# Thirty turns of the identity on TensorE ahead of the first block sums

### What does this kernel compute?

```python
h = tok(log_dt, Lambda, x, 1024)                  # complex exponentials: the "mixer"
h = concatenate([h, txt], axis=1)                 # 16 x (128 + 77) rows of 1024
h = h + attn0(layernorm(h), weight, mask)         # see below
h = h + ffn0(layernorm(h), ...)                   # quantised gate, up and down, inner width 512
h = h + attn1(layernorm(h), mask, weight, bias)
h = h + ffn1(layernorm(h), ...)                   # NF4 codes unpacked, inner width 2752, low rank added

def attn0(data, weight, mask):                    # blocks of 32 x 32
    block_mask = mask.reshape(nb, 32, kb, 32).sum(axis=(1, 3)) > 0
    return einsum('bsk,nk->bsn', data, weight * repeat(block_mask))
```

### What does the change do?

Before its first task TensorE waits for the two tables and then turns the 128x128 float32 identity 30 times into the PSUM tile `pR`, chunk by chunk. Nothing reads these results, and the first real turn of a tile overwrites them. The wait is one that TensorE's first turn of a tile has too.

```diff
@@ -126,6 +126,7 @@
 PIECES = [(t, q) for t in range(TILES) for q in range(1 if t == NARROW else 4)]
 LATE = 26 * P
 OFF_POOL = 5
+WARM_TURNS = 30
 
 
 PLACE = {
@@ -1282,6 +1283,9 @@
                         last = mm(o[:, half], qiT[:, k], wd[:, k, HALF * half:HALF * (half + 1)], start=(k == 0), stop=(k == FC - 1))
                 last.then_inc(down_done, 1)
 
+            pe.wait_ge(tables, 16 * 2)
+            for k in range(WARM_TURNS):
+                nc.tensor.transpose(pR[:, k % KC], ident32[:], ident32[:])
             in_places({
                 "sum_blocks": sum_blocks, "mixer_half": mixer_half, "turn_hs": turn_hs,
                 "turn_rows0": turn_rows(0), "turn_rows2": turn_rows(2), "turn_rows3": turn_rows(3),
```

### What does the profiler show before the change?

The page is one execution under the profiler, slowest core; times in us unless marked ns, Lnnn a source line. Parts: engine busy times, 40 slices in busy tenths (PEclk is TensorE's granted clock), DMA queues, the critical chain, the costliest instruction groups (busy, mean ns, idle before and its releaser), DMA issues.

```text
span 447.4 us, 4969 instructions; the slowest of 8 cores (438.3 to 447.4 us)
## 1 busy us (share of the span) xinstructions
PE 408.0 (91%) x1718; PEld 218.8 (49%) x1718; DVE 333.6 (75%) x499; ACT 293.1 (66%) x360; POOL 183.8 (41%) x126
## 2 busy tenths in 40 slices
PE   0397998699988999979999999999999999999995
PEld 0245653445444544735555555555445555555552
DVE  7979666266887766789999999878999999930000
ACT  4894699263354453588999899878999898710000
POOL 1300156277856643303645445434545463540000
PEclk9998999699999999989999999999999999999999
DMA  7999949990044121299989977766999998200000
GB/s 198 335 342 339 274 96 180 213 352 3 2 123 160 47 69 28 59 223 212 219 210 237 243 209 205 186 174 187 225 213 213 216 239 194 71 20 0 18 20 20
DMA packets 23009, 73.55 MB, mean 164 GB/s; under 512 B 3613, under 2 KB 5149, under 8 KB 22599
## 3 DMA queue, kind: packets, MB, share of 16 engines
q1 hardware_dynamic: 22119, 69.67, 59.0%
q0 software_dynamic: 432, 3.15, 4.3%
q10 hardware_dynamic: 432, 0.41, 0.3%
HBM read 74.68 MB, written 1.68 MB: 171 GB/s over the span
## 4 chain that ended last, share of the span: by engine, by line
PE 74%; DVE 8%; DMA 7%; POOL 4%; ACT 4%; issue 2%; SPq 0%; DVEq 0%; POOLq 0%
PE acc L1562 27%; PE acc L1516 26%; PE ly_pO L1247 9%; DMA w_gu<-in_wu 5%; PE ly_pO L1243 3%; PE ly_pO L1272 2%; DMA w_attn<-in_am 2%; DVE ly_st L864 1%; PE acc L1538 1%; PE ly_pO L686 1%; PE ly_pR L1176 1%; POOL ly_xsg L1114 1%; POOL ly_xsu L1115 1%; PE ly_pO L1282 1%; DVE nf_work L345 1%
## 5 line engine op out<-in xcount | busy, mean ns | idle before, releaser
L331 ACT ACTIVATE nf_work<-nf_work,ident_offs 128x1024 f32<-128x1024 f32 (+1 forms) x129 | 130.1, 1061 | 13.4 <-DVE nf_work L345 12.2
L345 DVE SCALAR_TENSOR_TENSOR nf_work<-nf_codes,nf_work 128x1024 f32<-128x1024 int32 (+1 forms) x114 | 126.6, 1165 | 0.2 <-ACT nf_work L331 0.2
L1516 PE MATMUL acc<-w_gu,w_attn 128*128 128x410 f32 x240 | 87.0, 519 | 0.0
L1516 PEld LDWEIGHTS acc<-w_gu,w_attn 128*128 128x128 f32 x240 | 45.4, 192 | 37.1 <-issue 37.1
L1562 PE MATMUL acc<-nf_x,un_pool 128*128 128x410 f32 x176 | 61.5, 508 | 0.0
L1562 PE MATMUL acc<-nf_x,w_attn 128*128 128x410 f32 x176 | 61.0, 507 | 0.0
L366 POOL TENSOR_TENSOR w_attn<-w_attn,un_pool 128x1024 f32<-128x1024 f32 x16 | 38.7, 2419 | 52.5 <-DVE w_attn L345 52.5
L1247 PE MATMUL ly_pO<-w_attn,ly_xnt 128*128 128x512 f32 x128 | 56.6, 595 | 0.3 <-ACT ly_xnt L1028 0.3
L1562 PEld LDWEIGHTS acc<-nf_x,un_pool 128*128 128x128 f32 x176 | 33.2, 189 | 28.0 <-issue 27.2
L1562 PEld LDWEIGHTS acc<-nf_x,w_attn 128*128 128x128 f32 x176 | 33.4, 190 | 27.3 <-issue 27.3
L331 ACT ACTIVATE nf_work<-nf_codes,ident_offs 128x1024 f32<-128x1024 int32 (+1 forms) x38 | 41.6, 1095 | 1.2 <-DVE w_attn L345 0.4
(11 more groups left out here) (199 smaller groups left out, 551.6 us busy)
## 6 DMA issues: line engine op xcount, KB each, us to landing
nf_codes<-in_codes SPq DMA_DIRECT2D x30, 512.0 KB, 7.5
un_pool<-in_absmax SPq DMA_DIRECT2D x48, 256.0 KB, 6.3
w_attn<-in_am SPq DMA_DIRECT2D x16, 512.0 KB, 17.5
w_attn<-in_aw SPq DMA_DIRECT2D x16, 512.0 KB, 15.5
nf_absmax<-in_absmax SPq DMA_DIRECT2D x28, 256.0 KB, 7.0
w_attn<-in_codes SPq DMA_DIRECT2D x6, 512.0 KB, 6.5
nf_codes<-in_codes SPq DMA_DIRECT2D x8, 384.0 KB, 6.4
un_pool<-in_absmax SPq DMA_DIRECT2D x10, 192.0 KB, 6.7
```

The costliest lines, as they stand in the source:

```text
L331: nc.scalar.activation(work[:, 0:n], (codes if i == 0 else work)[:, 0:n], ACT.Prelu, scale=scale, bias=offs[:, i:i + 1], alpha=leak).then_ ...
L345: nc.vector.scalar_tensor_tensor(out=(slots[u % len(slots)] if last else work)[:, 0:n], in0=codes[:, 0:n], scalar=offset, in1=work[:, 0:n] ...
L1516: last = mm(y, w[:, k * P:(k + 1) * P], xt[:, k], start=(k == 0 and (not odd or u == 1)), stop=(k == KC - 1 and odd))
```

### How long did it take before?

| | before |
|---|---|
| time, median of 2 runs | 448.16 us |
| the profiled execution: its time | 449.19 us |
| its span, slowest core (core 3) | 447.4 us |
| spans of the eight cores | 438.3 to 447.4 us |
| mean granted clock of the cores | 0.983 to 0.998 |
| TensorE busy | 408.0 us (91%) |
| VectorE busy | 333.6 us (75%) |
| ScalarE busy | 293.1 us (66%) |
| GpSimd busy | 183.8 us (41%) |

### Faster or slower?

The kernel now needs 0.51% less time.

| | before | with the 30 turns |
|---|---|---|
| time, median | 449.5 us (42 runs) | 447.69 us (43 runs) |
| ratio to before | | 0.9949, 95% interval 0.9933 to 0.9965 |
| spans of the eight cores, profiled execution | 438.3 to 447.4 us | 440.6 to 446.9 us |
| TensorE busy on the slowest core | 408.0 us | 412.6 us |
| mean granted clock of the cores | 0.983 to 0.998 | 0.972 to 0.980 |

The kernel became about 0.5% faster, 2.3 us of 449.5 us (449.5 x 0.0051). The two runs that stood ahead of the prediction, 448.16 us, lay at the lower end of what before takes. The spread of the cores narrowed: the slowest came down by 0.5 us in these two profiles and the fastest went up by 2.3 us. The time is that of the slowest core, so the gain itself is read from the 42 and 43 runs and not from these two.

The account below looks back on a forecast made before the run. The prediction took TensorE not to be the limit where the change acts, only behind the feed-forward weights' load; 2.5 us at about one in four gave 0.6 us off 448.16 us, or 447.5 us, range 445.2 to 448.9 us.

Parts of the forecast that it names:

- TensorE is idle until about 17 us: Kernel start: TensorE does nothing until 17.02 us, ScalarE releases its first block sums, so the turns delay nothing.
- The estimate that they take at most 7.3 us: Before the first block sum: thirty turns at 0.24 us apiece, begun near 8.2 us, end by 15.5 us.
- the clock would mostly be down again when the projection starts: Between last turn and projection at 23.56 us: 8 us with about 4 us of TensorE work, so the clock mostly drops.
- TensorE's clock at the first projection is what the turns can move: Projection at 23.56 us: the turns remove no work and can move only TensorE's clock, for about 2.5 us at most.
- VectorE's two waits of 0.50 and 2.03 us: Behind TensorE: VectorE idle for block sums; its chain leads over the mixer to the load of the feed-forward weights.
- 2.5 us at most, weighed at one in four, 0.6 us: Whole kernel: the most to be had, about 2.5 us, weighed at about one in four, gives 0.6 us off.
- The way to a slower kernel that the prediction named: Mixer products: shifted clock phase slows them on more cores (4.97 us against 3.70 us); kernel ends 1.3 us later.

Follow-up runs that it names:

- five wide products: The kernel before with 5 products of the identity by itself, 512 columns wide, in place of the 30 turns; 473.39 us beside 470.12 to 471.98 us of before.

### Why was the prediction right in the time and wrong in its reason?

The main cause of the measured 0.5% (0.9949 of before, 0.9933 to 0.9965) is not the work of the 30 turns but the 60 instructions that they put into TensorE's stream, which change the order of two loads. With 60 semaphore instructions in place of the turns, and no work in the array, the kernel took 0.9945 of before (0.9910 to 0.9980). With TensorE left alone and one 512 KB load issued 1.04 us later, behind the gate and up weights of the feed-forward layer instead of ahead of them, it took 0.9956 (0.9925 to 0.9987). The chain between the two: the instructions move a pause of TensorE ahead of the turn of a tile; ScalarE's copy of that tile and its next row sum of a mask chunk come later (the sum began at 59.23 us instead of 57.64 us on core 0); the load that the sum releases falls behind the gate and up weights; and the up weights, for which TensorE had been waiting on the slow cores, land at most 19.4 us behind their issue instead of 21.1 us. On the slowest core TensorE's wait for them fell from 5.18 to 2.82 us and the product behind the wait from 3.59 to 2.90 us, as less of it ran at the lower clock.

Point by point:

- That TensorE is idle until about 17 us, so that turns ahead of the first block sum delay nothing there: right. They took 5.3 to 6.4 us and were over by 15.1 us on every core; the first block sum began at 15.4 to 17.7 us, released by ScalarE. The estimate that they take at most 7.3 us held. What the turns delay came some 40 us later, by the moved pause, and the prediction had no term for it.
- That the clock would mostly be down again when the projection starts: right, and on all eight cores. The granted clock was 0.50 from 20.5 us on core 3, and the first eight records of the projection took 5.83 us in the mean beside 5.89 us before. The page "TensorE: Matmul & The Clock Gate" of the Trainium skill, section "Part 1: The HAM clock gate", says that how many products run slow at a start changes from run to run with the phase of the gate at the kernel's start. The traces fit that: in one and the same execution of before, the first eight records took 5.08 to 6.65 us on different cores.
- That TensorE's clock at the first projection is what the turns can move: this is the step that failed. The sum knew one way from the turns to the end: a faster projection, behind it VectorE's two waits of 0.50 and 2.03 us, so 2.5 us at most, weighed at one in four, 0.6 us. That way gave nothing that can be seen; with the turns the two waits were 0.60 and 2.03 us. The turns also lengthen an instruction stream, and on six cores of the profile before a pause of 0.45 to 2.4 us for "issue" (the engine waits for nothing that the profile shows) stood among the narrow products (256 columns wide) behind the mixer's second product. It wasn't read as something that an added instruction moves.
- The size: 0.6 us off was forecast and 2.3 us was measured. That the forecast of 447.5 us came near the measured 447.69 us is luck: it was reckoned from 448.16 us, two runs at the lower end of what before takes. The same 0.6 us off the 449.5 us of 42 runs would have said 448.9 us.
- The way to a slower kernel that the prediction named, the mixer's products at the lower clock on more cores and 449.5 us: such products did come and go (on three cores before, on one and on four in two profiles with the turns), each 1.3 to 1.7 us longer, but they come without the turns as well, and didn't decide the comparison.

Why the kernel isn't faster still: the moved pause costs the early cores. With the turns, five of the eight cores no longer wait for the weights; their chain runs through the pause (2.7 to 3.0 us on each of the five) and through a turn of a tile and narrow products at the lower clock behind it, and they end at 440.6 us or later, where the fastest core of before ended at 438.3 us. More runs say the same: on the chip of the later experiments the fastest core took 438.1 us before, 441.2 us with the 60 semaphore instructions and 438.7 us with the one load held back, and the slowest 447.9, 446.8 and 446.0 us (medians over 25, 11 and 11 comparable runs). What the early cores lose doesn't show in the time as long as another core is slower.

### What carries over to other kernels?

An instruction that does nothing is still an instruction: when some are added or taken away ahead of a long stretch, look where the engine's pauses for "issue" stand in both traces, and count the records ahead of them, before you ask what the work did. The dummy warm-up was worth nothing here, where a sparse stretch lay between it and the work that it was for. And where two queues are fed within a microsecond of each other, look which goes first: here one 512 KB load ahead of the weights that the slow cores wait for cost 0.4% of the kernel, and a changed wait wins it directly, without the pause's cost on the early cores.

### What did the runs show of the hardware?

- Where TensorE pauses here, it does so behind a fixed count of instructions: 342 or 343 product records with their weight loads in four different kernels (the kernel before, 30 turns, five wide products, 60 semaphore instructions), for 0.25 to 3.3 us. Two of the eight cores before had no such pause. It reads as the load of the next block of instructions: on core 0 a transfer of 0.02 MB on an instruction queue lies between 53.5 and 54.0 us before and between 51.0 and 51.5 us with the turns, and the pause ends 2 to 3 us behind it (55.98 and 54.02 us). With every load of the second weight one sum later (on another chip) that transfer lay between 50 and 52 us on all eight cores, where it lay between 52 and 54 us before, and the pause was gone on seven of them. No run took the load of instructions away, so this much is inferred.
- The page "Runtime: NRT & Kernel Launch" of the Trainium skill, section "Instruction fetch mechanics", says that instructions are fetched in blocks of 16 KiB by a queue of their own and that crossing a block's edge is mostly hidden. The transfers of 0.02 MB agree with the size. If the pause is such an edge, as inferred above, then this one wasn't hidden: it took 1.91 us on core 0 with the turns.
- A load on the hardware queue that was released about half a microsecond ahead of the issue of the up weights on the software queue moved nearly all of its 512 KB before they got going (0.50 MB against 0.13 MB in the 2 us shown). Released 0.3 us behind them (core 3 with the turns), it moved nothing in the next 4 us, while the weights moved 0.41 MB.
- Behind the moved pause TensorE's clock is mostly the lower one: the turn of a tile there took 1.10 us on core 3, behind the shortest pause (1.13 us), 1.25 us on core 0 (1.91 us) and 1.66 to 1.97 us on the six others (2.46 to 3.01 us), beside 1.06 us before. On core 1 the granted clock was 0.50 from 54 to 56 us.
- The first projection shows that a granted clock recorded as 1.00 early in a kernel need not be what the work got: before, eight products of 128x512 took 6.53 us on core 3 under a recorded 1.00, and the next eight of the same shape 3.68 us.
